# Cross-attention with a routed feed-forward layer: output weights split over two slots, base weights loaded into the place of the query sums

### What does this kernel compute?

```python
x = x + attention(layernorm(x), ctx, Wq, bq, Wkv, bkv, Wo, bo)
x = x + ffn(layernorm(x))

def attention(query, kv, ...):
    q = (query @ Wq + bq).reshape(B, L, 8, 4, 128)
    k_, v_ = split(kv @ Wkv + bkv)
    attn = softmax(einsum('blkgd,bmkd->bkglm', q, k) / sqrt(128))
    o = attn @ v
    return o @ Wo + bo

def ffn(x):
    y = x @ W_base.T + b_base
    z = x @ lora_A[active].T
    alpha = softmax(log(prior + EPS) + (x @ router_W.T + router_b)[active])
    return y + sum_e alpha_e * (z_e @ lora_B_e.T) * 2.0
```

### What was edited?

Four things. The tiles ot_hi and ot_lo change places in memory with raw_o, so that raw_o lies where the key buffers were and its first load is issued in slot -6. The split of the output weights of a group, all four heads in one slot before, is two heads in the last slot of a group and two in the first of the next. The base weights are loaded in slot LAST - 4 into sum_q as one transfer, have semaphores of their own, and are split in slots LAST - 3 and LAST - 2. The small matmuls of lora_weights stand in two pairs, at the head of slot LAST - 1 and of slot LAST + 1; with them bias_rows and its copies go one slot up, the copy of az goes one slot down, and the low part of unit LAST + 2 goes from VectorE to GpSimd.

```diff
@@ -174,7 +174,8 @@
 
         wo_hi = sb("wo_hi", [P, H, HID], F32R)
         wo_lo = sb("wo_lo", [P, H, HID], F32R)
-        raw_o = sb("raw_o", [P, H, HID])
+        ot_hi = sb("ot_hi", [P, 2, H * P], F32R)
+        ot_lo = sb("ot_lo", [P, 2, H * P], F32R)
         q_two_odd = sb("q_two_odd", [P, H, HALF])
         k_odd = sb("k_odd", [P, B * P])
         v_hi_odd = sb("v_hi_odd", [P, B, P], F32R)
@@ -189,8 +190,7 @@
         pt_raw = sb("pt_raw", [P, 2, H, H, BLK])
         pt_hi = sb("pt_hi", [P, H * P], F32R)
         pt_lo = sb("pt_lo", [P, H * P], F32R)
-        ot_hi = sb("ot_hi", [P, 2, H * P], F32R)
-        ot_lo = sb("ot_lo", [P, 2, H * P], F32R)
+        raw_o = sb("raw_o", [P, H, HID])
         k_even = sb("k_even", [P, B * P])
         v_hi_even = sb("v_hi_even", [P, B, P], F32R)
         v_lo_even = sb("v_lo_even", [P, B, P], F32R)
@@ -199,6 +199,7 @@
         v_hi, v_lo = [v_hi_even, v_hi_odd], [v_lo_even, v_lo_odd]
 
 
+        wb_raw = sum_q[:, :, :, :, :].rearrange("p i k c n -> p (i k c n)").rearrange("p (c n) -> p c n", c=C)
         wb_hi = xn_hi[:, 0:2, :, :].rearrange("p k c n -> p (k c) n")
         wb_lo = xn_lo[:, 0:2, :, :].rearrange("p k c n -> p (k c) n")
         x2_hi = [xn_hi[:, 4 + i, 0, :].rearrange("p (c n) -> p c n", c=C) for i in range(2)]
@@ -232,7 +233,7 @@
         job_ps = [score_ps[:, 0, :], score_ps[:, 1, :], att_ps[:, :], out_ps[:, :]]
 
 
-        small_in, ffn_in, bo_in, base_in = (sem(n) for n in ("small_in", "ffn_in", "bo_in", "base_in"))
+        small_in, ffn_in, bo_in, base_in, wb_in = (sem(n) for n in ("small_in", "ffn_in", "bo_in", "base_in", "wb_in"))
         ctx_in = [sem(f"ctx_in{b}") for b in range(B)]
         x_in = [sem(f"x_in{j}") for j in range(B)]
         rawv_in = [sem(f"rawv_in{i}") for i in range(2)]
@@ -276,6 +277,7 @@
         az_done, az_stored, bsel_done, bsel_hi, bsel_stored = (sem(n) for n in (
             "az_done", "az_stored", "bsel_done", "bsel_hi", "bsel_stored"))
         x2t_stored, x2hi_stored, x2lo_stored = sem("x2t_stored"), sem("x2hi_stored"), sem("x2lo_stored")
+        wb_hi_done, wb_lo_done = sem("wb_hi_done"), sem("wb_lo_done")
         lora_in_done, gate_step, gate_exped = sem("lora_in_done"), sem("gate_step"), sem("gate_exped")
         za_turned, za_hi, zat_stored = sem("za_turned"), sem("za_hi"), sem("zat_stored")
         ffn_done, out_added = sem("ffn_done"), sem("out_added")
@@ -311,7 +313,18 @@
 
         def pt_early(t):
 
-            return t != 1 and t <= LAST + 2
+            return t != 1 and t <= LAST + 1
+
+        def output_parts(u):
+
+            g, w = divmod(u, B)
+            if u == -1:
+                return [(0, h) for h in range(H)]
+            if w == B - 1 and 0 <= g < G - 1:
+                return [(g + 1, 0), (g + 1, 1)]
+            if w == 0 and 1 <= g < G:
+                return [(g, 2), (g, 3)]
+            return []
 
         def za_ps(b):
 
@@ -336,6 +349,8 @@
 
         ALL_SLOTS = range(FIRST_SLOT, UNITS + 2)
         LAST = UNITS - B
+
+        BASE_PARTS = {LAST - 3: (0, 1), LAST - 2: (2, 3)}
 
 
         @block.sync
@@ -412,7 +427,7 @@
                 sp.dma_start(xt_raw[:, :, :, :, :].rearrange("p a r k i -> p a (r k i)"),
                              x_kept[i, :, :, :]).then_inc(xt_in, 16)
 
-            def swap_blocks(t, first_o=False):
+            def swap_blocks(t):
 
                 kept = pt_kept[t % 2, :, :, :]
                 sp.wait_ge(turned, t + 1)
@@ -420,10 +435,6 @@
                     rows = slice(a * BLK, (a + 1) * BLK)
                     sp.dma_start(kept[:, a, :].rearrange("(c j) x -> j c x", c=H),
                                  turned_32[rows, :, :, :].rearrange("j c h i -> j c (h i)")).then_inc(pt_out, 16)
-                if first_o:
-                    sp.wait_ge(k_done, 2 * G)
-                    for h in range(H):
-                        load_o(0, h)
                 if t >= 2:
                     sp.wait_ge(ptlo_stored, t - 1)
                 sp.wait_ge(pt_out, 16 * H * (t + 1))
@@ -480,6 +491,9 @@
             load_values(0)
             for u in range(FIRST_SLOT, UNITS):
                 g, w = divmod(u, B)
+                if u == -6:
+                    for h in range(H):
+                        load_o(0, h)
                 if w == 0 and 1 <= g < G - 1:
                     load_values(g + 1)
                 if w == 1 and 0 <= g < G - 1:
@@ -503,12 +517,11 @@
                     sp.dma_start(bo_all[:, :], bo.to_broadcast([P, HID])).then_inc(bo_in, 16)
                 if u == 1:
                     load_values(1)
-                if u == LAST:
-                    for c in range(C):
-                        sp.wait_ge(wo_lo_done, H * (G - 1) + c + 1)
-                        sp.dma_start(raw_o[:, c, :], w_base[c, :, :]).then_inc(rawo_in[c], 16)
+                if u == LAST - 4:
+                    sp.wait_ge(wq_lo_done, NQ * G)
+                    sp.dma_start(wb_raw, w_base.rearrange("c p n -> p c n")).then_inc(wb_in, 16)
                 if unit(u + 3):
-                    swap_blocks(u + 3, u == max(LATE_JOBS))
+                    swap_blocks(u + 3)
                 for n in LATE_JOBS.get(u, ()):
                     spill_k(JOBS[n][1])
                 if u == LAST - 3:
@@ -639,8 +652,8 @@
                 minus(x2_lo[b % 2], x2_t, x2_hi[b % 2].bitcast(F32)).then_inc(x2lo_stored, 1)
 
             def base_low_part(c):
-                pool.wait_ge(wo_hi_done, H * G + c + 1)
-                minus(wb_lo[:, c, :], raw_o[:, c, :], wb_hi[:, c, :].bitcast(F32)).then_inc(wo_lo_done, 1)
+                pool.wait_ge(wb_hi_done, c + 1)
+                minus(wb_lo[:, c, :], wb_raw[:, c, :], wb_hi[:, c, :].bitcast(F32)).then_inc(wb_lo_done, 1)
 
             def values_low(g):
                 pool.wait_ge(v_hi_done, g + 1)
@@ -657,29 +670,24 @@
                 turn, _ = ffn_batches(u)
                 if u in VALUE_SLOTS:
                     values_low(VALUE_SLOTS[u])
-                if w == 7 and 0 <= g < G - 1:
-                    for h in range(H):
-                        low_o(g + 1, h)
+                for o_group, h in output_parts(u):
+                    low_o(o_group, h)
                 for g_, i in slot_products(u):
                     n = NQ * g_ + i + RING
                     if n < NQ * G:
                         if n % NQ in (0, 2):
                             sums(n // NQ, "a" if n % NQ == 0 else "b")
                         low_q(n)
-                if u == -1:
-                    for h in range(H):
-                        low_o(0, h)
                 if u in BO_SLOTS:
                     add_bo(BO_SLOTS.index(u))
                 if turn is not None:
                     x2_low(turn)
-                if unit(u + 2) and u > LAST:
+                if unit(u + 2) and u >= LAST:
                     pt_low(u + 2)
                 if LAST <= u < UNITS:
                     power(u - LAST, 1, 4 + u - LAST + 1)
-                if u in (LAST, LAST + 1):
-                    base_low_part(2 * (u - LAST))
-                    base_low_part(2 * (u - LAST) + 1)
+                for c in BASE_PARTS.get(u, ()):
+                    base_low_part(c)
 
 
         @block.scalar
@@ -754,8 +762,7 @@
 
             def high_o(g, h):
                 act.wait_ge(rawo_in[h], 16 * (g + 1))
-                if g:
-                    act.wait_ge(projected, H * (B * g - 1) + h + 1)
+                act.wait_ge(*((projected, H * (B * g - 1) + h + 1) if g else (k_done, 2 * G)))
                 copy(wo_hi[:, h, :], raw_o[:, h, :]).then_inc(wo_hi_done, 1)
 
             def store_qx(g, i):
@@ -852,6 +859,11 @@
                 nc.scalar.activation(gates[:, 1, :], gates[:, 0, :], ACT.Exp, bias=g_max[:, 0:1],
                                      accum_out=g_sum[:, 0:1]).then_inc(gate_exped, 1)
 
+            def base_high_part(c):
+                act.wait_ge(wb_in, 16)
+                act.wait_ge(q_done, NQ * (G - 1) + ORDER[G - 1].index(("b", 2)) + 1)
+                copy(wb_hi[:, c, :], wb_raw[:, c, :]).then_inc(wb_hi_done, 1)
+
             def store_zat(b):
                 act.wait_ge(za_turned, b + 1)
                 copy(za_stack[0:STACK, :], za_ps(b)).then_inc(za_hi, 1)
@@ -861,8 +873,15 @@
                 g, w = divmod(u, B)
                 if unit(u + 1) and pt_early(u + 1):
                     store_pt(u + 1)
+                parts = output_parts(u)
+                if w == 0 or u == -1:
+                    for o_group, h in parts[:2]:
+                        high_o(o_group, h)
                 if unit(u + 3):
                     exps(u + 3)
+                if w == B - 1:
+                    for o_group, h in parts[2:] if u == -1 else parts:
+                        high_o(o_group, h)
                 if turn is not None and u >= UNITS:
                     turn_x2(turn)
                 if mix is not None:
@@ -874,24 +893,19 @@
                     store_k(JOBS[n][1])
                 if u in VALUE_SLOTS:
```

(31 more changed lines are left out.)

### What did one profiled run look like?

One profiled execution on the slowest core, in us unless ns is written; L12 is line 12 of the kernel. 1 busy time (PEld: TensorE's weight loads), 2 busy tenths in 40 slices (PEclk: granted clock), 3 DMA queues, 4 the chain that ended last, 5 costly groups with the idle time before them and its releaser, 6 DMA issues.

```text
span 597.2 us, 8936 instructions
## 1 busy us (share of the span) xinstructions
PE 574.1 (96%) x2790; PEld 476.8 (80%) x2790; DVE 381.0 (64%) x654; ACT 328.5 (55%) x977; POOL 283.4 (47%) x293
## 2 busy tenths in 40 slices
PE   7999999989998999999999999999999999769997
PEld 6888888868887887888788878888887888558785
DVE  3783312467686777668766866767687667866654
ACT  5345476466656556565566555565656656434421
POOL 2457797453765474246526453642465222333321
PEclk9999999999999999999999999999999999879999
DMA  8988643456534543454455345444544434421301
GB/s 284 319 222 242 220 148 118 140 176 185 148 109 139 159 140 87 140 183 117 110 147 169 97 141 160 142 111 124 172 117 112 119 111 122 127 47 43 106 35 54
DMA packets 78306, 84.28 MB, mean 141 GB/s; under 512 B 8482, under 2 KB 51490, under 8 KB 78004
## 3 DMA queue, kind: packets, MB, share of 16 engines
q1 hardware_dynamic: 78260, 83.72, 48.1%
HBM read 54.33 MB, written 29.36 MB: 140 GB/s over the span
## 4 chain that ended last, share of the span: by engine, by line
PE 76%; DVE 10%; ACT 6%; issue 3%; POOL 2%; DMA 2%; SPq 1%; ACTq 0%; DVEq 0%
PE out_ps L1268 24%; PE score_ps L1243 7%; PE qx_ps L1180 4%; PE qx_ps L1179 4%; PE qx_ps L1178 4%; PE att_ps L1178 4%; PE att_ps L1180 3%; PE att_ps L1179 3%; ACT prob L782 3%; DVE pt_lo L949 2%; PE qy_ps L1180 2%; PE qy_ps L1178 2%; PE qy_ps L1179 2%; PE score_ps L1178 2%; PE score_ps L1179 2%
## 5 line engine op out<-in xcount | busy, mean ns | idle before, releaser
L782 ACT ACTIVATE prob<-score_ps,neg_max 128x128 f32<-128x128 f32 x256 | 90.6, 366 | 153.0 <-DVE neg_max L1014 153.0
L538 POOL TENSOR_TENSOR wq_lo<-sum_q,wq_hi 128x256 fp32r<-128x256 f32 x64 | 50.5, 795 | 122.2 <-ACT wq_hi L688 122.2
L1268 PE MATMUL out_ps<-wo_hi,ot_hi 128*128 128x512 f32 x256 | 101.9, 398 | 1.2 <-POOL wo_lo L538 1.1
L1268 PE MATMUL out_ps<-wo_hi,ot_lo 128*128 128x512 f32 x256 | 100.6, 393 | 0.0
L1268 PE MATMUL out_ps<-wo_lo,ot_hi 128*128 128x512 f32 x256 | 100.2, 391 | 0.0
L538 POOL TENSOR_TENSOR wo_lo<-raw_o,wo_hi 128x512 fp32r<-128x512 f32 x32 | 44.6, 1422 | 36.1 <-ACT wo_hi L688 36.1
L949 DVE TENSOR_TENSOR pt_lo<-pt_raw,pt_hi 128x512 fp32r<-128x512 f32 x59 | 57.1, 968 | 6.1 <-ACT pt_hi L688 5.5
L1040 DVE SCALAR_TENSOR_TENSOR ot_lo<-att_ps,bias_v,ot_hi 128x512 fp32r<-128x512 f32 x64 | 46.9, 733 | 20.0 <-ACT ot_hi L795 18.8
L1268 PEld LDWEIGHTS out_ps<-wo_hi,ot_hi 128*128 128x128 f32 x256 | 48.5, 189 | 13.3 <-POOL wo_lo L538 2.1
L538 POOL TENSOR_TENSOR wq_lo<-raw_q,wq_hi 128x256 fp32r<-128x256 f32 x48 | 41.5, 874 | 35.5 <-ACT wq_hi L688 35.5
L1268 PEld LDWEIGHTS out_ps<-wo_hi,ot_lo 128*128 128x128 f32 x256 | 48.3, 189 | 10.9
(11 more groups left out here) (194 smaller groups left out, 1293.7 us busy)
## 6 DMA issues: line engine op xcount, KB each, us to landing
pt_kept<-turned SPq DMA_DIRECT2D x256, 64.0 KB, 1.8
pt_raw<-pt_kept SPq DMA_DIRECT2D x64, 256.0 KB, 2.7
raw_q<-in_wq SPq DMA_DIRECT2D x32, 256.0 KB, 3.5
raw_o<-in_wo SPq DMA_DIRECT2D x32, 256.0 KB, 3.4
v_kept<-vst SPq DMA_DIRECT2D x16, 256.0 KB, 4.4
k_kept<-kst SPq DMA_DIRECT2D x12, 256.0 KB, 3.4
ctx_raw<-in_ctx_t SPq DMA_DIRECT2D x8, 256.0 KB, 5.7
raw_v<-in_wv SPq DMA_DIRECT2D x8, 256.0 KB, 5.1
```

Of the source, the lines that this page charges most:

```text
L538: return nc.gpsimd.tensor_tensor(dst, a, b, ALU.subtract)
L782: last = nc.scalar.activation(prob[:, h, :], score_ps[:, par, h * P:(h + 1) * P], ACT.Exp, bias=neg_max[:, par, h:h + 1], accum_out=exp_su ...
L1268: ins = nc.tensor.matmul(out_ps[:, :], s[:, par, cols], m[:, h, :], start=(h == 0 and i == 0), stop=(h == H - 1 and i == 2))
```

### What were the times without the change?

| | before |
|---|---|
| time, median of 3 | 599.22 us (598.43 to 599.45) |
| the profiled execution's time | 599.32 us |
| its span in the profile | 597.2 us |
| TensorE matmul busy | 574.1 us, 96% of the span |
| VectorE busy | 381.0 us, 64% |
| ScalarE busy | 328.5 us, 55% |
| GpSimd busy | 283.4 us, 47% |

### What was expected?

TensorE, busy 96% of the span, was taken to bound the kernel. Group changes 3.0 us, last-stage waits 9.2 less 1.0, clock 2.5, less new costs 2.0, sum to 11.7 us off: 587.5 us predicted, range 582 to 594.

### What happened to the run time?

The edit saved 2.3% of the run time.

| | before | after |
|---|---|---|
| time, median | 599.2 us (598.43 to 599.45) | 584.78 us (583.97 to 585.67) |
| ratio after to before, 95% interval | | 0.9766 (0.9747 to 0.9786) |
| the profiled execution's span | 597.2 us | 582.9 us |
| TensorE matmul busy | 574.1 us (96%) | 569.4 us (98%) |

The account below looks back on a forecast made before the run.

Parts of the forecast that it names:

- That TensorE bounds the kernel: Whole span: TensorE is busy 96% of it, so nearly every wait on its own queue is time, and nothing else is.
- Group changes, 3.5 us off and 0.5 back: Seven head-group changes: splitting ScalarE's four copies (2.20 us) two and two saves 3.5 us; late third and fourth wo_lo return 0.5.
- the 4.8 us of waits: TensorE's waits for pt_lo ascribed to the group changes: 8.5 us in all, less 3.7 in the last stage.
- The 0.5 us given back: Group changes: third and fourth wo_lo reach the projection with little to spare, costing 0.5 us.
- 8.7 us predicted: Last stage: 3.7 + 5.5 us of waits off, about 1 us back, clock 2.5 us off, new costs 2.0 us.
- The copies of the base weights (2.18 us) push out the low part of unit 58's probabilities, 3.7 us: Last stage: base weights' copies delay pt_lo of unit 58; loading them four slots earlier removes the 3.7 us wait.
- The wait of 5.5 us for the base weights: Last stage: low parts end 5.5 us after TensorE wants them; early load removes this, about 1 us returns at the gates.
- The clock, 2.5 us: Idle time dropped the clock; full clock over 3.55 and 5.00 busy us would save 3.0 us, counted as 2.5.
- The fall to 0.76: Clock over 5.00 busy us after the small lora matmuls; full clock there saves 1.2 us.
- The fall to 0.50: Clock over 3.55 busy us, put down to idle time; full clock there saves 1.8 us.
- New costs, 2 us: First lora matmuls wait up to 1 us for data; crowded slots 53 and 54 slow VectorE beside GpSimd, about 1 us.
- The way to slower: Slots 53 to 57: 1 MB load and crowding delay the probabilities' swap, TensorE waits at half clock, about 602 us; slower 0.05.

### Why was the prediction right, and where steps of it were not?

The main cause of the 14.4 us is the last stage, 8.2 of the 14.3 us by which the profiled spans differ, and in it the early load and split of the base weights. With them split as late as before and all else changed, the stage took 7.5 us more, TensorE waited 4.6 us for their low parts, and the clock ran at 0.50 behind that wait. But the early load and split alone, put into the kernel before, gained 4.1 us there, and all the rest without the early split 0.7 us; together they gained 8.2. Two waits stood one behind the other, and the clock fell behind whichever was left (0.65 and 0.67 behind the one of 3.7 us, 0.50 behind the one of 4.6), so the time came only as both went. The group changes gave 3.9 us and the start 2.2. The total was predicted within 2.7 us, and part of that is luck: the forecast took the 3.7 us and the group changes to be ScalarE's copies, and mostly they were not.

- That TensorE bounds the kernel and waits on its queue are time: right. Its waits came down from 19.8 to 9.9 us. The other 4.4 us are matmul time (574.1 to 569.4 us busy): clock, and the slow first matmul behind a wait (0.50 us against 0.39).
- Group changes, 3.5 us off and 0.5 back, as ScalarE's four copies in a row hold back the next turned probabilities: the part of the change was right and the size near, 3.9 us, but the mechanism failed at five of the six changes. With four heads split in one slot again, all of it came back (321.16 us from unit 8 to 55, 321.22 before, 317.35 after). But only at the first change did the high part of the probabilities come sooner (1.83 us behind the attention in place of 2.88). At the other five it came at the same distance, 1.78 us, and what got shorter was its low part on VectorE, 1.5 us beside four of GpSimd's low parts and 0.94 us beside fewer. That is 0.57 us a change, and each got 0.54 to 0.59 us shorter.
- The size of that term: 1.1 of the 4.8 us of waits were no group change but the wait of unit 1, which stayed (1.4 us), and each wait of 0.4 us cost 0.55 us; 0.11 of that is the slow first matmul behind it. The 0.5 us given back showed as 0.4 us at the first change, where the fourth low part comes late for the projection, and not at the others. The 0.8 us net of the first change is not steady, as two kernels with the old split took 1.2 us less there than the kernel before.
- The start: no term of its own in the sum. From the start to unit 8 it gave 2.2 us, as the output weights of group 0 are split before their projection wants them, where TensorE had waited four times for their low parts. With that split put back at the end of its slot, 2.1 us came back between units 1 and 2 and 1.0 us net up to unit 8, as unit 1 waited 1.0 us less. 0.5 of the 2.2 us lie ahead of unit 0, where kernels with the same code differ by up to 2 us. This missing term and 0.9 us more at the group changes, less 0.5 us in the last stage (8.7 us predicted, 8.2 measured), make up the 2.7 us between 587.5 predicted and 584.8.
- The copies of the base weights (2.18 us) push out the low part of unit 58's probabilities, 3.7 us: this step failed. The copies were done, and the high part made, before VectorE came to that low part, which stands behind a norm there. What the base weights did add in the kernel before came from GpSimd: beside their low parts the norm and unit 58's low part took 1.48 and 1.74 us, and 0.55 and 0.69 us without them, 2.0 us in all. With the base weights moved alone the wait still stayed at 3.73 us: their new place put the work ahead of it 1.8 us later against TensorE, and TensorE, at full clock from unit 56 to unit 57, came 0.9 us sooner.
- What took that wait away were two other parts of the change, put one at a time on top of the early base weights: the low part moved from behind the norm to GpSimd (2.19 us of wait left, 2.4 us gained), and the bias rows, 3.06 us on the chain to it, one slot up (2.44 us left, 1.5 us gained). The sum came out because they are part of the same change. Shares can't be given, as they overlap: each of them taken back alone cost 0.55 us and 2.84 us, and 1.88 us of the latter arose ahead of the bias rows, where the clock fell.
- The wait of 5.5 us for the base weights goes and about 1 us comes back at the gates: right, with 1.4 us.
- The clock, 2.5 us: the sum was about right (2.7 us of the last stage's gain are not waits), one of its causes not borne out. The fall to 0.76 was put down to the small lora matmuls. With all of them in one go, at the end of the same slot as before, the clock stayed at 1.00, and so it did behind them in the three kernels that had the early base weights and the old lora order; splitting and moving them was worth 1.1 us for their place. The fall to 0.50 does belong to the 5.5 us wait: it came back with it.
- New costs, 2 us: the lora matmuls waited 0.3 us for their data where up to 1 us was allowed. The crowding of slots 53 and 54 cost TensorE nothing there (the attention matmuls of units 53 to 55 keep their distance) but put the other engines behind: with the early base weights alone ScalarE's copies of the last output weights came 1.8 us later against TensorE, and in the kernel after 1.6 us of waits for ot_lo and wo_lo came up in slot 56, where the third and fourth output weight are now made. How those 1.6 us divide between the crowding and the new places of the lora matmuls and output weights was not tested.
- The way to slower, through the 1 MB load holding up the probabilities' swap: not seen. No wait of TensorE is put down to that swap.

### What carries over to other kernels?

Weights that wait for the place of other weights can go into any buffer that dies earlier, and the split then fits into slots where the helper engines have time left; this was worth most where the wait also dropped the clock (7.5 us for a wait of 4.6). When two waits stand one behind the other on the engine that bounds the kernel, removing either gives a fraction (here 4.1 and 0.7 us, against 8.2 together), so an experiment on one part alone tells too little, and one that takes it back alone too much. Before a wait is put down to the copies ahead of it, follow the chain one or two instructions further on the engine that released it: here it led to a norm and to two small instructions. And compare the lengths of the instructions on that chain, not only their order: GpSimd's low parts, on no such chain themselves, made the group changes 0.55 us longer through VectorE.

### What did the runs show of the hardware?

VectorE's instructions grow beside GpSimd's low parts. The norm (q_one) took 1.48 us beside one in the kernel before and 0.55 us in the kernel after, a 128x4 gate multiply 1.04 against 0.23 us, and pt_lo 1.74 against 0.69 us. The maxima (neg_max) kept 0.68 us also beside a low part, as at 504.50 in the kernel after, within a run of low parts from 501.30 to 506.96. From the timeline of the kernel before:

```profile
528.73 2.66 POOL L538 TENSOR_TENSOR xn_lo<-raw_o,xn_hi 128x512 fp32r<-128x512 f32 x2
528.80 1.48 DVE L974 TENSOR_SCALAR q_one<-y,mean_rstd 128x512 f32<-128x512 f32 x1 [0.68 <-POOL mean_rstd L563]
...
530.38 1.04 DVE L1100 TENSOR_SCALAR gates<-gates,g_inv 128x4 f32<-128x4 f32 x1
```

The Trainium skill, page "SBUF — State Buffer", section "Who interferes with whom", has VectorE and GpSimd share one pair of ports, locked for a whole instruction, with tensor_reduce never taking it; the trace agrees (1.48 against 0.55 us, and 0.68 us unchanged). The early split moved these low parts away from the norm and the gates.

The granted clock did not follow the small matmuls. In the kernel before it fell behind sixteen of them (0.76 from 510 to 515 us); in the kernel after with the same sixteen in one go it stayed at 1.00, and also in the three kernels with the base weights early and the sixteen in one go. With the bias rows late it fell to 0.66 from 500 to 505 us, behind eight of them and a wait of 0.61 us, where a wait of 0.34 us had no such effect in the kernel after. Nor did it follow the length of a wait alone: behind 3.75 us it was 1.00 from 520 to 525 us in the kernel before, and behind 3.73 us 0.65 with the base weights early. The matmuls start 0.43 us apart where it is low, and 0.23 us at full clock. The Trainium skill, page "TensorE: Matmul & The Clock Gate", section "What's actually happening", states two levels, 1.2 and 2.4 GHz, and none between; the trace agrees, with 0.43 and 0.23 us. What tips it in these cases stays open.
